# An audio tower of three layers on one core: the early addition and mid-step rows on VectorE, GpSimd's decay ahead of the input remainder, and the front end's first group moved back

## The chip, the cores and the metric

The kernel runs on one core of a Trainium2 chip. The core has five engines that work side by side and meet only through semaphores: TensorE (PE, matrix products into PSUM, with its weight loads as PEld), VectorE (DVE), ScalarE (ACT), GpSimd (POOL) and SyncE (SP, which issues the transfers). Each engine works through its own list in order. The metric is the device time of one execution in microseconds.

## The reference

The input is 64 clips of 125 frames with 256 features. Three layers follow, all in float32:

- Token layer: frames 2t and 2t+1 are joined to a row of 512; `h = tanh(pair @ Wd.T + bd)`, `y = h @ Wp.T + bp`, and a layer norm with gamma and beta. This leaves 62 rows per clip.
- Attention with 16 heads of 16 on the normalised rows: `q = x Wq`; keys and values come from a latent `(x Wk + x Wv) W_down` of 64 columns. The scores are scaled, clipped to 10000, multiplied by a decay `exp(-0.0001 |i - j|)`, clipped and put through a softmax; the heads go through `Wo` and are added to the rows.
- A feed-forward layer with four experts of 1024 on the newly normalised rows: every row runs all four with a relu, and a gate `u = sigmoid(x Wu + bu)` decides by row and step which of them are added, with weights u/i.

## The kernel before, in words

Every product is made of three: an operand is split into a rounded part (`..._hi`, a copy on ScalarE) and a remainder (`..._lo`, a subtraction on VectorE or GpSimd), and `split_product` (L984) issues hi x hi, hi x lo and lo x hi.

The rows are worked on in 32 tiles of two clips (124 rows), which make 16 pairs. One loop of 40 steps runs through all three layers as a pipeline; each engine's block has its own `step(s)`, and the order of calls in it is the order of that engine's list. In step s, PE works on

- the hidden layer of the token layer in groups of 128 columns (`hidden`, L989): four groups per step for s < FAST = 7, then two per step until step 24, named `turned[0]` (the first group) and `turned[3]`; the groups from step 7 on all use PSUM bank 5. ScalarE's `hidden` (L591) takes the tanh `hT` (L597) and the rounded copy `hT_hi` (L600), GpSimd's `hidden_lo` (L479) the remainder `hT_lo` (L484);
- the y product (`front_end`, L1004; its bias product is L1018): two tiles per step up to step 7, one per step (`ym`) in steps 9 to 26, then in bank 5 as well, so that it waits for the tanh of the step's first group. VectorE's `y_center` and `y_scale` (L833, L851) and GpSimd's `y_norm` (L473) do its norm;
- attention of tile s-4 and s-5 (`n4`, `n5`): scores L1094; VectorE clips them (L875), GpSimd multiplies by the decay (L516), VectorE takes the row maximum (L900) and subtracts it (the shift, L904), ScalarE the exponential (L681), VectorE the row sum and its inverse (L916, L919). A step later PE transposes the probabilities (L1131) and the inverse sums (L1138) and makes the product with the values (`pv`, L1162); VectorE scales the heads (`oT`, L913), ScalarE rounds (`oT_hi`, L685), GpSimd takes the remainder (`oT_lo`, L525), and PE makes the output product (`wo`). Then follow the residual addition (L925), the norm's statistics, GpSimd's power (L533) and the normalised rows `xn2` (L945), which PE transposes in the next step (L1104);
- the norm ahead of attention (`norm_pair`): in odd steps, two tiles at a time, statistics (L954, L957), GpSimd's power (L538, L540) and the rows `xn` (L963), which PE transposes at the beginning of the next, even step (L1123);
- the feed-forward layer in units: from step 8 one unit of the first expert in the middle of a step (`ua`) and one at its end (`ud`), from step DENSE = 29 on four units per step. `first_layer` and `second_layer` (L1023, L1050) are its products, `ffn_hidden` (L603) and `ffn_lo` (L791, the remainder L795) what stands between, and `add_output` (L798, the addition L806) adds a finished item of two tiles into `resid`. The second layer's first unit of an item waits for the addition of the item before, as both use the same PSUM bank.

In odd steps from 7 on, ScalarE and GpSimd also split the next pair's input (`split_x`: L567, and the remainder `x_lo`, L470). In steps 3, 4, 6, 7 and 27, 28 GpSimd makes remainders of expert weights (L489, L494) at the end of its step. After step 39 the other experts run as a plain loop over chunks of eight tiles.

The order of the lists around the change is written out by hand. On VectorE the additions of even steps stand behind the shift, the scaled heads behind them, and the statistics and `xn` near the end of the step, around `ffn_lo(ud)`. GpSimd's power for `xn` stands behind the power for `xn2`. On PE the first group stands ahead of `second_layer(ua - 1)` and `pv`, on ScalarE ahead of the exponential.

## Time and profile before

| | |
|---|---|
| median of 3 runs | 1177.32 us (1174.68 to 1177.58) |
| profiled execution | 1175.32 us |
| its span | 1173.1 us |
| PE busy | 1073.6 us, 92% |
| VectorE busy | 640.9 us, 55% |
| ScalarE busy | 625.9 us, 53% |
| GpSimd busy | 299.9 us, 26% |
| mean granted clock of PE | 0.972 |
| moved by DMA | 58.50 MB, mean 50 GB/s |

The profile cuts the span into 40 slices. Each digit is the busy share of a slice in tenths (9 is 90% or more); PEclk is the granted clock of TensorE, in tenths of full speed:

```profile
PE   4877798889888898879999999999999999999997
DVE  2546666677667677666667432324546555434433
ACT  3455665576665665557666455444444444444443
POOL 3455544355443553243212001100000000000000
PEclk8989999899999999989999999999999999999999
```

The steps of the pipeline end near 660 us, in the 23rd slice; behind that PE's row has nines alone. Busy times of PE overlap, since matrix products are pipelined: how far a stretch is from full is better read from the waits.

### The profile page before, as it was taken

The numbers are of one execution on the slowest core, as the hardware profiler recorded it, in microseconds if no ns is written. First come the engines' busy times: TensorE is split into PE (matmuls) and PEld (weight loads), VectorE is DVE, ScalarE is ACT, GpSimd is POOL, SyncE is SP. The second block draws the span as 40 slices with busy tenths as digits, with TensorE's granted clock in tenths as the row PEclk, the third lists the DMA queues.
The fourth block names the chain that finished last, engine by engine and source line by source line (L and its number), as shares of the span: only waits on it lengthen the run. The fifth ranks groups of instructions, "written<-read, shape, count | busy, mean of one in ns | idle before, by whom it ended". The sixth has DMA issues, their size and how long they took to land.

```text
span 1173.1 us, 22258 instructions
## 1 busy us (share of the span) xinstructions
PE 1073.6 (92%) x8920; PEld 996.4 (85%) x8920; DVE 640.9 (55%) x1311; ACT 625.9 (53%) x1303; POOL 299.9 (26%) x353
## 2 busy tenths in 40 slices
PE   4877798889888898879999999999999999999997
PEld 4867688889888888768989999999999999999997
DVE  2546666677667677666667432324546555434433
ACT  3455665576665665557666455444444444444443
POOL 3455544355443553243212001100000000000000
PEclk8989999899999999989999999999999999999999
DMA  5201110011110100403101121131121120112311
GB/s 170 72 18 72 36 36 30 7 36 37 36 36 2 36 19 19 143 1 108 37 19 36 36 70 36 35 116 61 36 70 36 35 70 35 54 53 62 96 53 35
DMA packets 29370, 58.50 MB, mean 50 GB/s; under 512 B 3410, under 2 KB 19540, under 8 KB 28244
## 3 DMA queue, kind: packets, MB, share of 16 engines
q1 hardware_dynamic: 29268, 57.09, 15.1%
q8 instruction: 71, 1.16, 0.4%
q14 instruction: 31, 0.25, 0.1%
HBM read 44.89 MB, written 12.19 MB: 49 GB/s over the span
## 4 chain that ended last, share of the span: by engine, by line
PE 75%; DVE 10%; POOL 6%; issue 4%; ACT 4%; DMA 0%; SPq 0%; DVEq 0%; ACTq 0%; POOLq 0%
PE psum L985 23%; PE psum L987 22%; PE psum L986 22%; PE psum L1162 1%; PE psum L1094 1%; DVE row_max L900 1%; DVE fh_lo L795 1%; DVE xn L963 1%; PE psum L1131 1%; PE psum L1173 1%; POOL h_rstd L533 1%; DVE resid L806 1%; ACT fh_hi L618 1%; PE psum L1123 1%; POOL x_lo L470 1%
## 5 line engine op out<-in xcount | busy, mean ns | idle before, releaser
L795 DVE TENSOR_TENSOR fh_lo<-psum,fh_hi 128x496 fp32r<-128x496 f32 x256 | 172.4, 673 | 346.5 <-ACT fh_hi L618 346.3
L985 PE MATMUL psum<-we_hi,fh_hi 128*128 128x256 f32 x1024 | 293.1, 286 | 36.1 <-DVE resid L806 31.2
L986 PE MATMUL psum<-we_lo,fh_hi 128*128 128x256 f32 x1024 | 291.0, 284 | 0.0
L987 PE MATMUL psum<-we_hi,fh_lo 128*128 128x256 f32 x1024 | 291.0, 284 | 0.0
L614 ACT ACTIVATE psum<-psum,b1T 128x496 f32<-128x496 f32 x168 | 108.9, 648 | 244.7 <-PE psum L987 244.7
L985 PEld LDWEIGHTS psum<-we_hi,fh_hi 128*128 128x128 f32 x1024 | 196.3, 192 | 46.7 <-issue 33.9
L985 PE MATMUL psum<-x_hi,we_hi 128*128 128x248 f32 (+1 forms) x688 | 231.3, 336 | 0.2 <-DVE fh_lo L795 0.2
L986 PE MATMUL psum<-x_lo,we_hi 128*128 128x248 f32 (+1 forms) x688 | 228.6, 332 | 0.0
L987 PE MATMUL psum<-x_hi,we_lo 128*128 128x248 f32 (+1 forms) x688 | 228.1, 332 | 0.0
L986 PEld LDWEIGHTS psum<-we_lo,fh_hi 128*128 128x128 f32 x1024 | 196.5, 192 | 6.0
L987 PEld LDWEIGHTS psum<-we_hi,fh_lo 128*128 128x128 f32 x1024 | 197.0, 192 | 0.0
L618 ACT ACTIVATE fh_hi<-psum 128x496 fp32r<-128x496 f32 x256 | 150.2, 587 | 8.2
L987 PEld LDWEIGHTS psum<-x_hi,we_lo 128*128 128x128 f32 x688 | 130.0, 189 | 13.0
L985 PEld LDWEIGHTS psum<-x_hi,we_hi 128*128 128x128 f32 x688 | 130.5, 190 | 6.7 <-DVE fh_lo L795 0.4
L986 PEld LDWEIGHTS psum<-x_lo,we_hi 128*128 128x128 f32 x688 | 130.6, 190 | 6.2
L612 ACT ACTIVATE psum<-psum,b1T 128x248 f32<-128x248 f32 x176 | 70.4, 441 | 104.3 <-PE psum L987 104.2
L494 POOL TENSOR_TENSOR we_lo<-we_raw,we_hi 128x512 fp32r<-128x512 f32 x24 | 30.7, 1289 | 305.9 <-ACT we_hi L626 305.9
L985 PE MATMUL psum<-x_hi,wdT_hi 128*128 128x248 f32 x256 | 74.2, 290 | 16.9 <-POOL x_lo L470 11.5
L516 POOL TENSOR_TENSOR probs<-probs,decay 128x992 f32<-128x992 f32 x32 | 74.6, 2331 | 41.6 <-DVE probs L875 41.6
L484 POOL TENSOR_TENSOR hT_lo<-hT,hT_hi 128x248 fp32r<-128x248 f32 x64 | 55.4, 865 | 90.5 <-ACT hT_hi L600 90.3
L986 PE MATMUL psum<-x_lo,wdT_hi 128*128 128x248 f32 x256 | 72.9, 285 | 0.0
L987 PE MATMUL psum<-x_hi,wdT_lo 128*128 128x248 f32 x256 | 72.8, 284 | 0.0
(141 smaller groups left out, 1848.4 us busy)
## 6 DMA issues: line engine op xcount, KB each, us to landing
x_hi<-x_spill SPq DMA_DIRECT2D x21, 496.0 KB, 3.5
x_lo<-x_spill SPq DMA_DIRECT2D x21, 496.0 KB, 4.5
x_raw<-in_xT_dram SPq DMA_DIRECT2D x16, 496.0 KB, 3.5
we_raw<-in_w_dram SPq DMA_DIRECT2D x6, 1024.0 KB, 7.4
x_spill<-x_hi SPq DMA_DIRECT2D x16, 248.0 KB, 2.5
x_spill<-x_lo SPq DMA_DIRECT2D x16, 248.0 KB, 2.7
out_dram<-resid SPq DMA_DIRECT2D x16, 192.0 KB
resid<-in_w_dram SPq DMA_DIRECT2D x2, 1024.0 KB, 6.8
```

Source lines behind the costliest of these rows:

```text
L470: nc.gpsimd.tensor_tensor(x_lo[:, :, :].rearrange("p k c -> p (k c)"), x_raw[:, :, :].rearrange("p k c -> p (k c)"), x_hi[:, :, :].rearran ...
L484: nc.gpsimd.tensor_tensor(hT_lo[:, p % 2, g, :, 0:S], hT[:, gi % 2, :].rearrange("p (b t) -> p b t", t=S), hT_hi[:, p % 2, g, :, 0:S].bitc ...
L494: nc.gpsimd.tensor_tensor(we_lo[e % 2][:, part(i)], we_raw[:, part(i)], we_hi[e % 2][:, part(i)].bitcast(F32), ALU.subtract).then_inc(we_l ...
L516: nc.gpsimd.tensor_tensor(probs[:, n4 % 2, :, 0:S], probs[:, n4 % 2, :, 0:S], decay[:, :].unsqueeze(1).broadcast_to([P, HEADS, S]), ALU.mu ...
L533: nc.gpsimd.tensor_tensor(h1_rstd[:, :], h1_ve[:, :], neg_half[:, 0:1], ALU.pow).then_inc(h1_rstd_ok, 1)
L612: last = nc.scalar.activation(ps_f(i)[:, PC * g:PC * (g + 1)], ps_f(i)[:, PC * g:PC * (g + 1)], ACT.Relu, bias=b1T[:, col:col + 1])
L614: last = nc.scalar.activation(ps_f(i), ps_f(i), ACT.Relu, bias=b1T[:, col:col + 1])
L618: nc.scalar.activation(fh_hi[:, i % SLOTS, :, 0:S], ps_f_clips(i), ACT.Copy).then_inc(f_hi_ok, 1)
L795: nc.vector.tensor_tensor(fh_lo[:, i % SLOTS, :, 0:S], ps_f_clips(i), fh_hi[:, i % SLOTS, :, 0:S].bitcast(F32), ALU.subtract).then_inc(f_l ...
L985: nc.tensor.matmul(dst, lhs_hi, rhs_hi, start=first, stop=False)
L986: nc.tensor.matmul(dst, lhs_hi, rhs_lo, start=False, stop=False)
L987: return nc.tensor.matmul(dst, lhs_lo, rhs_hi, start=False, stop=last)
```

## The change

Nothing is added to the work and nothing taken from it: every instruction of before is still there, once, and its waits on semaphores with it. What changes is the place of some of them in the lists:

- VectorE: in even steps from 10 to 28 the addition into `resid` moves up, ahead of `ffn_lo(ua)` and the row maximum. The statistics of the norm ahead of attention move from the step's end to the place behind the shift, and `xn` to the place behind the inverse row sums. The head scaling gets a name, `scale_heads`; up to step 7 it stands ahead of the shift, later where it was, which is now behind the statistics.
- GpSimd: from step 7 on the input remainder stands behind the decay. The power for `xn` moves up, behind `oT_lo`.
- PE and ScalarE: from step 7 on the first hidden group of a step moves back: on PE behind `pv`, on ScalarE behind the exponential.

```diff
@@ GpSimd, step(s)
-                if s and x_pair(s) is not None:
+                if 0 < s < FAST:
                     split_x(x_pair(s))
...
                     nc.gpsimd.tensor_tensor(probs[:, n4 % 2, :, 0:S], probs[:, n4 % 2, :, 0:S],
                                             decay[:, :].unsqueeze(1).broadcast_to([P, HEADS, S]), ALU.mult).then_inc(decay_ok, 1)
+                if s >= FAST and x_pair(s) is not None:
+                    split_x(x_pair(s))
                 for t in y_tiles(s)[:2]:
...
                     nc.gpsimd.tensor_tensor(oT_lo[:, :, :], oT[:, :, :], oT_hi[:, :, :].bitcast(F32), ALU.subtract).then_inc(oT_lo_ok, 1)
+                p = norm_pair(s)
+                if p is not None:
+                    pool.wait_ge(h0_mv_ok, 2 * p + 2)
+                    nc.gpsimd.tensor_tensor(h0_ve[:, :], h0_mv[:, :, 1], eps[:, :], ALU.add).then_inc(h0_ve_ok, 1)
+                    pool.wait_ge(h0_ve_ok, p + 1)
+                    nc.gpsimd.tensor_tensor(h0_rstd[:, :], h0_ve[:, :], neg_half[:, :], ALU.pow).then_inc(h0_rstd_ok, 1)
                 hidden_lo(turned[1])
...
                 hidden_lo(turned[2])
-                p = norm_pair(s)
-                if p is not None:
-                    pool.wait_ge(h0_mv_ok, 2 * p + 2)
...
                 hidden_lo(turned[3])
@@ ScalarE, step(s)
-                hidden(turned[0])
+                if s < FAST:
+                    hidden(turned[0])
...
                     nc.scalar.activation(probs[:, n4 % 2, :, 0:S], probs[:, n4 % 2, :, 0:S], ACT.Exp).then_inc(probs_ok, 1)
+                if s >= FAST:
+                    hidden(turned[0])
@@ VectorE
+            def scale_heads(n):
+                if not tile_in(n):
+                    return
+                dve.wait_ge(pv_sum, n + 1)
+                dve.wait_ge(inv_T_ok, n + 1)
+                after(dve, oT_lo_ok, n)
+                nc.vector.tensor_tensor(oT[:, :, :], ps_oT, inv_T[:, :, :], ALU.mult).then_inc(oT_ok, 1)
@@ VectorE, step(s)
+                if s < DENSE and s % 2 == 0 and s >= 10:
+                    add_output((s - 10) // 2)
                 y_center(y0)
                 ffn_lo(ua)
...
                 y_scale(y1)
+                if s <= FAST:
+                    scale_heads(n5)
                 if tile_in(n4):
                     dve.wait_ge(max_ok, n4 + 1)
...
                                             ALU.subtract).then_inc(shift_ok, 1)
+                p = norm_pair(s)
+                if p is not None:
+                    dve.wait_ge(h0_ok, 2 * p + 2)
+                    for j in range(2):
+                        nc.vector.bn_stats(h0_stats[:, j, :], tile_rows(2 * p + j)).then_inc(h0_st_ok, 1)
+                    for j in range(2):
+                        dve.wait_ge(h0_st_ok, 2 * p + j + 1)
+                        nc.vector.bn_aggr(h0_mv[:, j, :], h0_stats[:, j, :]).then_inc(h0_mv_ok, 1)
                 ffn_lo(ub)
-                if s < DENSE and s % 2 == 0 and s >= 10:
-                    add_output((s - 10) // 2)
-                if tile_in(n5):
-                    dve.wait_ge(pv_sum, n5 + 1)
...
+                if s > FAST:
+                    scale_heads(n5)
...
                     nc.vector.reciprocal(row_inv[:, :], row_sum[:, :]).then_inc(inv_ok, 1)
+                if p is not None:
+                    dve.wait_ge(h0_rstd_ok, p + 1)
+                    after(dve, xn_turned, p)
+                    for j in range(2):
+                        nc.vector.tensor_scalar(xn[:, j, :], tile_rows(2 * p + j), h0_mv[:, j, 0:1], h0_rstd[:, j:j + 1],
+                                                ALU.subtract, ALU.mult).then_inc(xn_ok, 1)
                 if s >= DENSE:
                     add_output(unit(ua)[0])
...
                 ffn_lo(uc)
                 if gate_pair(s) is not None:
                     gate_weights(gate_pair(s))
-                p = norm_pair(s)
-                if p is not None:
-                    dve.wait_ge(h0_ok, 2 * p + 2)
...
                 ffn_lo(ud)
-                if p is not None:
-                    dve.wait_ge(h0_rstd_ok, p + 1)
...
@@ PE, step(s)
-                hidden(turned[0], y_before(s + 1) if s == FAST else y_before(s))
+                if s < FAST:
+                    hidden(turned[0], 0)
                 first_layer(ub)
                 second_layer(None if ua is None else ua - 1)
...
                     last.then_inc(pv_sum, 1)
+                if s >= FAST:
+                    hidden(turned[0], y_before(s + 1) if s == FAST else y_before(s))
```

## Rows read from the trace of the kernel before

**Rows 1.** Waits of PE from 0 to 162 us: total us, times, longest us.
```profile
PE psum L1123 <- DVE xn L963: 10.3, 4, 3.6
PE psum L985 <- POOL oT_lo L525: 8.7, 4, 3.6
```

**Rows 2.** Waits of PE from 162 to 466.2 us.
```profile
PE psum L985 <- DVE resid L806: 23.6, 8, 3.0
PE psum L1123 <- DVE xn L963: 5.2, 8, 0.7
```

**Rows 3.** Waits of PE from 466.2 to 545 us.
```profile
PE psum L985 <- DVE resid L806: 7.7, 2, 4.3
PE psum L1123 <- DVE xn L963: 5.0, 2, 3.4
```

**Rows 4.** Stretches: length, busy PE, PEld, DVE, ACT, POOL (instructions), granted clock, DMA share, GB/s.
```profile
162.00:466.20 304.20, 275.49 (x2812) 257.11 (x2811) 211.77 (x460) 191.08 (x448) 140.13 (x159) 0.97 0.09 28
466.20:545.00 78.80, 61.20 (x590) 54.97 (x593) 51.28 (x110) 44.72 (x105) 29.26 (x32) 0.91 0.25 87
...
298.90:302.30 3.40, 3.40 (x44) 3.01 (x44) 1.37 (x2) 0.89 (x4) 0.42 (x1) 0.50 0.00 0
302.30:370.50 68.20, 60.99 (x621) 57.01 (x621) 49.04 (x109) 44.39 (x103) 33.28 (x38) 1.00 0.10 31
```

**Rows 5.** Timeline of step 14, PE: start, length, instruction, idle before and releaser.
```profile
252.98 1.07 PE L1094 MATMUL psum<-k_exp,q_sb 64*64 64x248 f32 x16
...
262.51 0.36 PE L985 MATMUL psum<-we_hi,fh_hi 128*128 128x256 f32 x1 [2.95 <-DVE resid L806]
...
264.11 0.65 PE L1162 MATMUL psum<-pT,v_bd 128*32 128x64 f32 x32
...
265.03 0.28 PE L1018 MATMUL psum<-bias,ones 128*128 128x256 f32 x1
266.58 0.39 PE L985 MATMUL psum<-wo_hi,oT_hi 128*128 128x256 f32 x1
...
271.67 1.07 PE L1094 MATMUL psum<-k_exp,q_sb 64*64 64x248 f32 x16
```

**Rows 6.** Timeline of step 14, the other engines.
```profile
256.38 0.68 DVE L891 TENSOR_TENSOR xnT_lo<-psum,xnT_hi 128x496 fp32r<-128x496 f32 x1
...
261.49 0.87 DVE L806 SCALAR_TENSOR_TENSOR resid<-psum,w_gate,resid 128x256 f32<-128x256 f32 x2
261.61 1.03 ACT L681 ACTIVATE probs<-probs 128x992 f32<-128x992 f32 x1 [1.01 <-DVE probs L904]
...
265.78 0.74 POOL L525 TENSOR_TENSOR oT_lo<-oT,oT_hi 128x256 fp32r<-128x256 f32 x1 [3.68 <-ACT oT_hi L685]
```

**Rows 7.** Timeline of step 15.
```profile
272.77 0.67 POOL L484 TENSOR_TENSOR hT_lo<-hT,hT_hi 128x248 fp32r<-128x248 f32 x1 [2.70 <-ACT hT_hi L600]
272.80 1.19 DVE L875 TENSOR_SCALAR probs<-psum 128x992 f32<-128x992 f32 x1 [0.27 <-PE psum L1094]
...
275.96 2.34 POOL L516 TENSOR_TENSOR probs<-probs,decay 128x992 f32<-128x992 f32 x1
...
279.06 0.47 ACT L597 ACTIVATE hT<-psum,bd_sb 128x248 f32<-128x248 f32 x1 [0.70 <-PE psum L987]
279.56 1.19 DVE L904 TENSOR_TENSOR probs<-probs,row_max 128x992 f32<-128x992 f32 x1
...
280.05 1.22 POOL L484 TENSOR_TENSOR hT_lo<-hT,hT_hi 128x248 fp32r<-128x248 f32 x1 [1.75 <-ACT hT_hi L600]
...
283.31 0.28 PE L985 MATMUL psum<-wo_hi,oT_hi 128*128 128x256 f32 x1
...
286.85 0.41 DVE L945 TENSOR_SCALAR xn<-resid,h_mv,h_rstd 128x256 f32<-128x256 f32 x1 [0.43 <-POOL h_rstd L533]
...
288.30 1.07 PE L1094 MATMUL psum<-k_exp,q_sb 64*64 64x248 f32 x16
...
288.49 0.70 POOL L540 TENSOR_TENSOR h_rstd<-h_ve,neg_half 128x2 f32<-128x2 f32 x1
```

More of the change, by code:

```diff
@@ L534, in step @@
                 hidden_lo(turned[2])
-                p = norm_pair(s)
-                if p is not None:
-                    pool.wait_ge(h0_mv_ok, 2 * p + 2)
-                    nc.gpsimd.tensor_tensor(h0_ve[:, :], h0_mv[:, :, 1], eps[:, :], ALU.add).then_inc(h0_ve_ok, 1)
-                    pool.wait_ge(h0_ve_ok, p + 1)
-                    nc.gpsimd.tensor_tensor(h0_rstd[:, :], h0_ve[:, :], neg_half[:, :], ALU.pow).then_inc(h0_rstd_ok, 1)
                 hidden_lo(turned[3])
@@ L905, in step @@
                                             ALU.subtract).then_inc(shift_ok, 1)
-                ffn_lo(ub)
-                if s < DENSE and s % 2 == 0 and s >= 10:
-                    add_output((s - 10) // 2)
-                if tile_in(n5):
-                    dve.wait_ge(pv_sum, n5 + 1)
-                    dve.wait_ge(inv_T_ok, n5 + 1)
-                    after(dve, oT_lo_ok, n5)
-                    nc.vector.tensor_tensor(oT[:, :, :], ps_oT, inv_T[:, :, :], ALU.mult).then_inc(oT_ok, 1)
+                p = norm_pair(s)
[6 more added lines that the diff above has]
+                        nc.vector.bn_aggr(h0_mv[:, j, :], h0_stats[:, j, :]).then_inc(h0_mv_ok, 1)
+                ffn_lo(ub)
+                if s > FAST:
+                    scale_heads(n5)
                 if tile_in(n4):
@@ L949, in step @@
                     gate_weights(gate_pair(s))
-                p = norm_pair(s)
-                if p is not None:
-                    dve.wait_ge(h0_ok, 2 * p + 2)
-                    for j in range(2):
-                        nc.vector.bn_stats(h0_stats[:, j, :], tile_rows(2 * p + j)).then_inc(h0_st_ok, 1)
-                    for j in range(2):
-                        dve.wait_ge(h0_st_ok, 2 * p + j + 1)
-                        nc.vector.bn_aggr(h0_mv[:, j, :], h0_stats[:, j, :]).then_inc(h0_mv_ok, 1)
-                ffn_lo(ud)
-                if p is not None:
-                    dve.wait_ge(h0_rstd_ok, p + 1)
-                    after(dve, xn_turned, p)
-                    for j in range(2):
-                        nc.vector.tensor_scalar(xn[:, j, :], tile_rows(2 * p + j), h0_mv[:, j, 0:1], h0_rstd[:, j:j + 1],
-                                                ALU.subtract, ALU.mult).then_inc(xn_ok, 1)
+                ffn_lo(ud)
             split_wd(0)
```

## The prediction

> **What bounds the kernel now.** I read the page's busy times and its 40 slices first: TensorE (PE) is the busiest engine, and after 660 us it has hardly a gap, so the change can only pay before that. Then I took the table of waits for PE alone, cut at the places where the steps change character. From 0 to 162 us (steps 0 to 8, the steps below FAST and two more) PE waits 10.3 us in four waits for the normalised rows `xn`, and 8.7 us in four waits for `oT_lo` [rows 1]. From 162 to 466 us (steps 9 to 25, eight pairs of an odd and an even step and one odd step more) there are only two kinds: eight waits of about 3 us for the addition into `resid` (L806), 23.6 us, and eight short ones for `xn`, 5.2 us [rows 2]. From 466 to 545 us it is again those two, 7.7 and 5.0 us [rows 3]. Third, the table of stretches: the granted clock is 0.97 in the middle stretch and 0.91 in the late one, and right behind one of the 3 us waits a stretch stands at 0.50, that is at 1.2 GHz [rows 4]. So a wait is paid twice, as idle time and, after some of them, as slow matrix products. The middle loses up to 0.03 x 304 = 9 us that way, the last stretch 0.09 x 79 = 7 us.
>
> The profiled execution took 1175.32 us (span 1173.1 and 2.2 around it); the median of the runs shown is 1177.32, 2.0 above it. I sum against the profiled one and add the 2.0 at the end. A difference of 0.3% (3.5 us) is about what a measurement of this kernel can tell from no change.
>
> **The change part by part, middle stretch, even step.** Step 14 starts at 252.98 and the next at 271.67: 18.69 us [rows 5]. It holds 2.95 us of waiting for the addition and 5.2 / 8 = 0.65 us for `xn` [rows 2], so 15.1 us without them. What is late next?
>
> The addition moves up behind `xnT_lo`, which ends at 257.06 [rows 6]. Without the `xn` wait all of this comes 0.65 earlier, at 256.4; two additions of together 0.87 end at 257.3. The second layer's product, which needs them, was ready at 262.51 - 2.95 = 259.56 behind the first group of the hidden layer; in the new order the group comes later (12 products; the 13 of the y product take 266.58 - 265.03 = 1.55 [rows 5], so 1.5), and it is ready at 259.56 - 1.5 - 0.65 = 257.4. Addition: no wait, 0.2 at most.
>
> The second layer then takes 1.6 (262.51 to 264.11 [rows 5]), so the `pv` product starts at 259.0 and the moved group, 0.6 behind it, ends near 261.1. Here a new wait appears. ScalarE now has the exponential ahead of the group's tanh. The exponential started at 261.61 after waiting for the shift [rows 6], so now at 260.96, and ends at 262.0; the tanh takes 0.47 [rows 7] and ends at 262.5. The y product writes the same PSUM bank (5) as the group and has to wait for that tanh; PE would be ready for it at 261.35: the group's start at 259.6, its 1.5, and the value product between, 0.3 (of the 0.92 from `pv` to the y product [rows 5], 0.6 are `pv`). New wait: 1.1 us. Behind the tanh stand its rounded copy, the group's remainder on GpSimd and `oT_lo`. From a tanh's start to its remainder's start it is 280.05 - 279.06 = 0.99, the remainder alone 0.67 [rows 7], `oT_lo` 0.74 [rows 6]: 262.0 + 0.99 + 0.67 + 0.74 = 264.4. The y product (1.55) ends PE's cover at 264.1, so the attention's output product waits 0.3 us more. From that product to the next step's start it was 271.67 - 266.58 = 5.1 [rows 5]. New even step: 264.4 + 5.1 - 252.98 = 16.6 us, 2.1 less. Bounds: 15.1 if the ScalarE queue has slack that I do not see, and 18.7 if the tanh is 2 us later than this.
>
> **Odd step.** Step 15 runs from 271.67 to 288.30, 16.63 us, with no wait on PE. GpSimd now takes the decay first. The clip ends at 273.99, so the decay (2.34) runs from 274.1 to 276.4 and the input remainder (as long) from 276.4 to 278.8 [rows 7]; the group was done when its tanh began at 279.06 [rows 7], so it started near 277.5; behind second layer and `pv` it begins 1.6 + 0.6 later, near 279.7, so the remainder is covered with 0.9 to spare, and without that cover it would cost PE one for one. The row maximum no longer waits for a decay that ended at 278.30 [rows 7]; the shift starts near 278.5 instead of 279.56 (an estimate: the wait was about 1 us). There it meets the input remainder: in this step the remainder of a group that started inside the shift took 1.22 and ended 0.52 after the shift's end, against 0.67 alone [rows 7], so one of them stops while the other runs. I take 0.25 of waiting for the shift, which then ends near 279.95, the exponential at 281.0. The tanh waits for its group instead (281.1) and ends at 281.6, before the y product needs it at 281.8. `oT_lo`: 281.1 + 0.99 + 0.67 + 0.74 = 283.5 against a product that was due at 283.31: 0.2 to 0.4 us of new wait; I take 0.4.
>
> The Trainium skill (SBUF — State Buffer, section "Who interferes with whom") says that VectorE with two SBUF inputs and a reading GpSimd contend for one port pair, and that whoever issues first holds it for the whole instruction. The trace agrees (1.22 against 0.67). By that rule the new order costs these 0.25 us in each odd step; if the two shared the port, the sum below would be 2 us lower.
>
> The moved statistics and `xn` on VectorE. The statistics (two passes over 256 columns, like `xn2`'s 0.41 [rows 7], and two short aggregates: estimated at 1 us) now stand ahead of the head scaling; the scaled heads wait for the exponential on ScalarE anyhow, so this is hidden. `xn` waits for GpSimd's power, which now stands behind `oT_lo`: 283.5 + 0.2 + 0.70 [rows 7] = 284.4, and two instructions of 0.41 later, at 285.2, VectorE takes up the y statistics. They could have begun when the y product ended, which the start of the next product at 283.31 marks within 0.2, so they are 1.7 us late, and behind them the residual addition and `xn2`. `xn2` ended at 287.26 [rows 7], so now near 289.0; PE transposes it 1.0 us after the next start, at 289.7. Hidden with 0.7 us to spare; beyond that each microsecond costs PE one. Bounds for the odd step: 16.63 and, if GpSimd is 2 us later, 18.3.
>
> Sum of the middle: eight pairs x (0.4 - 2.1) = -13.6. Of the clock's 9 us I take back 8: a pair then has 1.8 us of waiting in three pieces instead of 3.6 in two close to each other. Bounds: 0 and -9. Together **-21.6**.
>
> **Early steps.** The longest `xn` wait, 3.6 us [rows 1], goes nearly whole, and with it the slow products behind it: -4.9. Of the others little is won: in steps 4 to 8 GpSimd is the chain (input remainder, decay, y power, weight remainders), and what PE gains at the transposes it waits out at the next tanh or at `oT_lo`; -0.8 in step 4. The 8.7 us for `oT_lo` stay. The head scaling ahead of the shift lengthens the chain to the exponential by one short multiply, 0.43 as for one of the two additions [rows 6], in steps 5 and 6: +0.9. In step 7 the group's tanh and copy come in front of `oT_hi` as well: 0.99 + 0.43 = +1.4. Sum **-3.4**; bounds +3 (nothing won) and -11 (all `xn` waits).
>
> **Last steps before 545 us.** 7.7 + 5.0 = 12.7 us of waiting [rows 3] and up to 7 of clock [rows 4]. In steps 26 and 28 there is no hidden group, and in 28 no y product either, between `pv` and the output product, so the chain decay, shift, exponential, `oT_lo` ends bare there, and in steps 28 and 29 GpSimd enters with the weight remainders. In step 29 `xn` stands ahead of the dense addition and delays it by a microsecond or two. I take 60% of the 12.7: **-7.5**; bounds +2 and -19.8.
>
> Total -21.6 - 3.4 - 7.5 = -32.5: 1175.3 - 32.5 = 1142.8, plus 2.0 is about **1144 us**.
>
> **The rivals.**
> 1. *The clock falls all the same.* The new waits are smaller but every step has some. Then the middle gives -13.6 alone, the early part -2 and the late one -4: 1158. For it: slow stretches follow waits [rows 4]. Against: the 68 us behind that slow stretch hold two pairs with 3.6 us of waiting each and stand at 1.00 [rows 4].
> 2. *No new waits.* The tanh is not held and `oT_lo` is covered: the middle gives 28.8 [rows 2] and 8 of clock, the total is about -48: 1129. Against: the exponential waited for the shift already.
> 3. *The bank is the new bound (slower).* One mechanism: the moved group's tanh, queued behind the exponential, releases bank 5 to the y product in the 16 steps from 9 to 24, and each microsecond by which it is later than worked out is a microsecond of PE there. The whole gain is gone at 32.5 / 16 = 2.0 us per step; at 3 us it is +15.5, 1193. That would take a shift that is stopped by a whole GpSimd product (2.3 us) in every step; in even steps GpSimd has none to run then.
> 4. *VectorE's queue closes in odd steps.* `xn` waiting for the power holds the y statistics, the residual addition and `xn2`. With 3 us more, 2.3 beyond the spare 0.7, in eight odd steps: 18 us given back, 1163. For it: VectorE works in order and the wait is new there. Against: the spare, and that the end of the odd step loses its two tasks.
>
> **How the numbers follow.** Forecast 0.60, rival 1 0.15, rival 2 0.12, rival 3 0.06, rival 4 0.07. The forecast's own range, from the step bounds at half their width, is 1134 to 1152; to leave out no more than 2 in 10 I reach to rivals 1 and 2 and give 1129 to 1161. Slower by over 0.3%: rival 3, 0.06. Within 0.3%: 0.04, from the far ends of rivals 1 and 4. Faster: 0.90.
>
> **What would show it.** In the waits for PE the addition L806 should be gone before 466 us and `xn` L963 almost everywhere; in their place a wait of the y product (L1018) for ScalarE's tanh, about 1 us in even steps, and `oT_lo` with some tenths per step. Even steps near 16.6, odd ones near 17.0; a mean clock of 0.99 or more in the middle. A wait of the addition that remains, even steps above 18, or odd steps above 18 would prove the sum wrong.

## The result and the profile after

The changed kernel takes 1148.72 us (median of 4 runs, 1147.96 to 1151.42) beside 1176.12 us of the kernel before on the same chip (4 runs, 1174.68 to 1177.58): a ratio of 0.9771, with a 95% interval of 0.9749 to 0.9794. Faster, by 27 us. The forecast was 1144. The profiled execution took 1151.42 us, 2.7 above its median, while that of before lies 0.8 below its own; of the 23.9 us between these two, each stretch of the kernel has its part, read from the first product of the scores in each step:

| stretch | forecast | before | after | difference |
|---|---|---|---|---|
| start to step 9 | -3.4 | 161.98 | 166.31 | +4.3 |
| steps 9 to 24 | -21.6 | 290.26 | 266.30 | -24.0 |
| steps 25 to 29 | -7.5 | 92.09 | 87.79 | -4.3 |
| step 30 to the end | 0 | | | 0.0 |

The waits for PE (total us, times, longest us), first from 0 to 162 us, then to 441, then to 521 us:

```profile
PE psum L997 <- POOL oT_lo L527: 14.3, 4, 3.9
...
PE psum L997 <- ACT hT L599: 4.0, 1, 4.0
...
PE psum L1030 <- ACT hT L599: 8.5, 8, 1.1
...
PE psum L997 <- POOL oT_lo L527: 9.9, 4, 5.4
PE psum L997 <- issue: 1.6, 1, 1.6
```

The middle line is the core of it: the 23.6 us for the addition and the 5.2 us for `xn` [rows 2] are gone, and one wait of 1.1 us for the tanh stands in each even step instead. In the early steps `xn` [rows 1] is gone too, but `oT_lo` went from 8.7 to 14.3 us, and the last line is, by its time, step 29's wait for the dense addition (the profile names no releaser). The table of stretches of the same execution (length, busy PE, PEld, DVE, ACT, POOL, granted clock, DMA share, GB/s), cut at the steps 4, 5, 9, 25 and 30:

```profile
61.50:80.00 18.50, 12.43 (x96) 11.21 (x96) 8.39 (x14) 8.81 (x21) 11.12 (x12) 0.87 0.09 28
80.00:166.30 86.30, 68.52 (x605) 62.74 (x604) 45.94 (x99) 45.11 (x105) 44.33 (x54) 0.85 0.11 37
166.30:432.60 266.30, 257.56 (x2657) 238.37 (x2656) 197.54 (x440) 180.38 (x425) 122.48 (x152) 1.00 0.10 30
432.60:520.40 87.80, 73.98 (x729) 67.32 (x728) 58.76 (x129) 54.79 (x129) 34.55 (x39) 0.92 0.24 84
```

The middle now runs at a clock of 1.00 (0.97 before [rows 4]); the early steps stand at 0.85. One even step (14) of after, in order of time (start, length, engine, instruction, idle before and releaser), the answer to [rows 5, 6]:

```profile
249.98 1.07 PE L1106 MATMUL psum<-k_exp,q_sb 64*64 64x248 f32 x16
...
253.13 0.87 DVE L811 SCALAR_TENSOR_TENSOR resid<-psum,w_gate,resid 128x256 f32<-128x256 f32 x2
...
254.15 0.36 PE L997 MATMUL psum<-we_hi,fh_hi 128*128 128x256 f32 x1
...
256.52 1.19 DVE L921 TENSOR_TENSOR probs<-probs,row_max 128x992 f32<-128x992 f32 x1
...
257.74 1.03 ACT L684 ACTIVATE probs<-probs 128x992 f32<-128x992 f32 x1 [1.81 <-DVE probs L921]
...
258.68 0.45 ACT L599 ACTIVATE hT<-psum,bd_sb 128x248 f32<-128x248 f32 x1
...
259.28 0.35 PE L1030 MATMUL psum<-bias,ones 128*128 128x256 f32 x1 [1.06 <-ACT hT L599]
...
260.27 0.75 POOL L527 TENSOR_TENSOR oT_lo<-oT,oT_hi 128x256 fp32r<-128x256 f32 x1
...
261.07 0.39 PE L997 MATMUL psum<-wo_hi,oT_hi 128*128 128x256 f32 x1
```

The addition ends at 254.00, just before the product that needs it at 254.15. The group's last product is issued at 257.71, but its tanh starts only at 258.68, as the exponential ends on ScalarE; the y product, ready at 258.2, waits for bank 5. The next step starts at 266.15: 16.17 us.

### The profile page after: what moved, and what is told of

Its sections match the earlier page's. It is cut to its first block, busy times and chain, and to the rows that moved or that the text cites. A ratio compares the mean times of both kernels' runs of the same rounds, so it can differ in the third digit from the quotient of the medians.

```text
span 1149.3 us, 22258 instructions
## 1 busy us (share of the span) xinstructions
PE 1074.3 (93%) x8920; PEld 995.0 (87%) x8920; DVE 631.6 (55%) x1311; ACT 625.6 (54%) x1303; POOL 286.8 (25%) x353
## 4 chain that ended last, share of the span: by engine, by line
PE 78%; DVE 8%; POOL 6%; ACT 4%; issue 3%; DMA 0%; SPq 0%; DVEq 0%; ACTq 0%; POOLq 0%
PE psum L997 25%; PE psum L998 23%; PE psum L999 23%; PE psum L1106 2%; DVE probs L921 2%; POOL probs L516 1%; DVE row_max L915 1%; PE psum L1143 1%; DVE fh_lo L800 1%; POOL x_lo L470 1%; ACT hT L599 1%; POOL we_lo L494 1%; POOL we_lo L489 1%; PE psum L1116 1%; PE psum L1175 1%
## 5 line engine op out<-in xcount | busy, mean ns | idle before, releaser
L997 PE MATMUL psum<-x_hi,wdT_hi 128*128 128x248 f32 x256 | 77.9, 304 | 19.9 <-POOL x_lo L470 13.0
L484 POOL TENSOR_TENSOR hT_lo<-hT,hT_hi 128x248 fp32r<-128x248 f32 x64 | 43.4, 679 | 146.6 <-ACT hT_hi L602 146.2
L998 PE MATMUL psum<-x_lo,wdT_hi 128*128 128x248 f32 x256 | 75.3, 294 | 0.0
```

Source lines behind the costliest of these rows:

```text
L484: nc.gpsimd.tensor_tensor(hT_lo[:, p % 2, g, :, 0:S], hT[:, gi % 2, :].rearrange("p (b t) -> p b t", t=S), hT_hi[:, p % 2, g, :, 0:S].bitc ...
L997: nc.tensor.matmul(dst, lhs_hi, rhs_hi, start=first, stop=False)
L998: nc.tensor.matmul(dst, lhs_hi, rhs_lo, start=False, stop=False)
```

## Experiments

All ratios are to the kernel before on the same chip, with 95% intervals.

**The addition late again.** `add_output` back behind the shift.

```diff
-                add_output((s - 10) // 2)   # behind xnT_lo
                 ...                         # row maximum, shift, statistics
                 ffn_lo(ub)
+                add_output((s - 10) // 2)
```

> The changed kernel with one thing undone: VectorE's early addition (L811) stands again behind the shift and ahead of the head scaling, in the even steps 10 to 28; the normalisation's early place, the decay ahead of the input remainder and the group's later place stay. Theory (the addition was the wait that ended last in the even steps, and VectorE's order alone made it late): in the changed kernel's even steps the shift ends at 257.7 on its step's clock (step that starts at 249.98) and the second layer that needs the addition starts at 254.15; an addition of 0.87 behind the shift holds it to 258.6, so PE waits about 4.4 us there, the 1.07 us wait for the tanh shrinks to about 0.3, and an even step gets about 3.7 us longer: eight steps give +29, steps 26 and 28 another +3 to +6, and stretches at 1.2 GHz come back: together +30 to +45 us, about as slow as the kernel before or slower. Rival (it is worth only what the old waits were worth less the new one, 2.95 - 1.07 = 1.9 us per step): +15 us. Second rival (the decay's new place alone brings the shift and with it the addition early enough): under +8 us.

1.0246 (1.0220 to 1.0272): 1204 us, 2.5% slower than the kernel before. Waits for PE in the middle (steps 9 to 24):

```profile
PE psum L997 <- DVE resid L811: 34.6, 8, 4.3
PE psum L1030 <- ACT hT L599: 3.3, 8, 0.4
```

The theory's 4.4 and 0.3 us came as 4.3 and 0.4. Its sum was too small: the even steps are 21.2 to 22.7 us, not 19.9, as stretches at 1.2 GHz follow the waits. Without the addition's move the other parts make the kernel worse: PE reaches the second layer earlier, with the group no longer ahead of it, and waits 4.3 us there instead of 2.95.

**The normalisation late again.** Statistics, power and `xn` back at the end of the odd step.

> The changed kernel with one thing undone: statistics and rows xn of the normalisation (L927, L930, L944) on VectorE and their power on GpSimd stand again at the end of the odd step, the rest stays changed. Theory (xn is late by itself, as before): in an odd step of the middle xn would end near 251.6 on a clock on which PE asks for it at 251.3, so 0.3 to 0.7 us of waiting come back in each of eight steps (+2.4 to +5.6), 3 to 5 us in step 2, and 1 to 4 us in the late steps, less what step 29 gains (xn ahead of its dense addition, 1 to 2): +7 to +15 us in all. Rival (xn was hidden once the addition was early, and its wait in VectorE's queue costs as much as it saves): within 2 us of the changed kernel.

0.9823 (0.9797 to 0.9848), 0.5% above the changed kernel (6 us), just under the theory's range; against the second measurement of the changed kernel (0.9789, below) it is 4 us, and the intervals meet. The profile is clearer. In the middle:

```profile
PE psum L1030 <- ACT hT L599: 8.8, 8, 1.1
PE psum L1135 <- DVE xn L975: 4.3, 8, 0.5
```

The eight waits for `xn` came back at 0.53 each, and steps 9 to 24 take 272.4 us instead of 266.3. In step 29 the late place is better: 21.10 us against 24.40. So the early normalisation is worth some 6 us in the middle and costs 3.3 at one place.

**The head scaling late again in steps 5 to 7.**

> The changed kernel with one thing undone: in steps 5 to 7 the scaling of the heads (L870) stands behind the shift again instead of ahead of it. Theory (the 7.7 us by which the early steps came out worse than forecast come from GpSimd's chain of decay, y power, shift, exponential and oT_lo, in which the scaling is only one link): each of the three steps is shorter by that link, 0.42 us, up to twice that where PE's products behind it run at 1.2 GHz: -1 to -2.5 us. Rival (the scaling's place is what lengthened the steps 5 to 7 by 0.6, 2.6 and 3.9 us and drew the three stretches of 6.8 us at 1.2 GHz there): -5 to -8 us.

0.9767 (0.9744 to 0.9789): not to be told from the changed kernel. In its profile steps 5 to 7 are 64.04 us against 67.33 and, in the second profile of the changed kernel (below), 68.16. Of the 3.3 us between the first two, 0.8 are PE's waits (13.0 against 13.8) and 2.4 its busy time (51.1 against 53.5, at a clock of 0.88 against 0.83). So the link itself is worth 0.8 us, near the theory's 1; whether the clock's part belongs to it, one profile does not show. The rival's -5 to -8 is not there.

**The group at its old place again.**

```diff
-                if s < FAST:
-                    hidden(turned[0], 0)
+                hidden(turned[0], 0 if s < FAST else ...)   # PE, ahead of the second layer
-                if s >= FAST:
-                    hidden(turned[0])
+                hidden(turned[0])                           # ScalarE, ahead of the exponential
```

> The changed kernel with one thing undone: the front end's first group (its products on PE, its tanh and copy on ScalarE) stands at its old place in all steps, ahead of the second layer and of the exponential; the decay stays ahead of the input remainder. Theory (the group's move pays only where the input remainder is late): in the odd steps PE asks for the remainder at 238.7 on a clock on which it ends at 239.94, a wait of about 1.2 us in each of eight; in the even steps the 1.07 us wait for the tanh goes and the step is about 0.85 shorter; step 7 waits some 2 us longer for the y rows L853 with the head products behind it, step 8 is 1 to 1.5 shorter. Sum: +3 (1.2 x 8 - 0.85 x 8) to +8 us. Rival (the new wait for the tanh is a pure loss, and odd steps have slack for the remainder): -7 to -9 us.

0.9777 (0.9753 to 0.9802), no difference; the theory's sum (+3 to +8) was too high, the rival's too low. In the middle both terms came as the theory has them:

```profile
PE psum L997 <- POOL x_lo L470: 9.5, 8, 1.2
PE psum L997 <- POOL oT_lo L527: 2.3, 8, 0.3
```

The odd step is 18.03 instead of 17.1, as the group waits 1.2 us for the input remainder; the even step is 15.06 instead of 16.17. The move buys in odd steps what it loses in even ones, and the wait in odd steps is there only because the decay goes first.

**Heads ahead of the exponential, in steps 5 to 8 and from step 26.** ScalarE rounds the heads, and VectorE scales them, before the softmax work; in steps 7 and 8 GpSimd also takes `oT_lo` ahead of the first group's remainder.

```diff
+                if s <= FAST + 1 or s >= 26:
+                    scale_heads(n5)        # VectorE, ahead of the row maximum
+                if s <= FAST + 1 or s >= 26:
+                    round_heads(n5)        # ScalarE: oT_hi, ahead of the exponential
+                if s in (FAST, FAST + 1):
+                    hidden_lo(turned[0])   # GpSimd, behind oT_lo
```

> The changed kernel with the attention heads served first in steps 5 to 8 and from step 26 on: VectorE scales the heads (L870) ahead of the row maximum, ScalarE rounds them (L690) ahead of the exponential, and in steps 7 and 8 GpSimd takes oT_lo ahead of the group's remainder. Steps 9 to 25 are the changed kernel's. Theory (the early waits for oT_lo, 3.05, 3.57, 3.83 and 3.88 us, and the late ones, 1.27, 1.65, 5.42 and 1.54 us, stand only because the rounded heads queue on ScalarE behind an exponential that waits for the shift): in steps 7 and 8 they go whole, in 5 and 6 about half stays as a wait for the second group's tanh, which still stands behind the exponential (1.3 and 1.9 us), in step 28 some 1.5 us stay; idle time -11 early and -8 late, and of the stretches at 1.2 GHz there 4 to 12 us come back: -20 to -31 us against the changed kernel, a ratio to the kernel before of 0.950 to 0.961. Rival (oT_lo is late by GpSimd's own queue: weight remainders, input remainder, decay): 0 to -5 us, a ratio of 0.973 or more.

0.9890 (0.9869 to 0.9911): 1.2% worse, where the theory wanted 2% better. By stretches the theory is right in the early steps and wrong in the late ones. Steps 5 to 8 take 73.3 us instead of 86.3, and no wait for `oT_lo` is left in them:

```profile
80.00:153.30 73.30, 62.97 (x609) 56.55 (x608) 44.12 (x91) 44.32 (x103) 43.95 (x54) 0.92 0.13 43
```

From 421 to 620 us, however (four of seven lines):

```profile
PE psum L1006 <- issue: 7.1, 3, 2.7
PE psum L1006 <- DVE resid L820: 6.9, 3, 2.3
PE psum L1125 <- DVE xn L980: 5.1, 3, 2.4
PE psum L1152 <- DVE probs L897: 4.8, 1, 4.8
```

Each dense step from 30 on became 3 us longer. VectorE's rows of step 30 show why:

```profile
522.61 0.42 DVE L879 TENSOR_TENSOR oT<-psum,inv_T 128x256 f32<-128x256 f32 x1 [2.36 <-PE psum L1184]
...
527.85 0.79 DVE L820 SCALAR_TENSOR_TENSOR resid<-psum,w_gate,resid 128x256 f32<-128x256 f32 x2
```

The scaling now waits 2.36 us for PE's head products with the row maximum, the shift and the dense addition queued behind it, and PE waits for that addition.

**The addition alone**, on the kernel before.

> The kernel before with one part of the change alone: the early addition on VectorE in the even steps 10 to 28; input remainder ahead of the decay, the group ahead of the second layer, the normalisation late, all as before. Theory (in the middle the addition is the whole gain, and the group's later place costs the even step 1.1 us and the odd one 0.45): even steps 15.1 + 0.65 of waiting for xn = 15.7, odd steps 16.6, a pair 32.3 to 32.4 against 33.3 of the changed kernel and 36.0 before; against the kernel before -26 to -31 in the middle with the clock, -3 to -8 in the late steps, 0 in the early ones: -30 to -39 us, a ratio of 0.967 to 0.974, as fast as the whole change or faster. Rival (the parts need one another: without the decay's earlier place and the group's later one the shift or the input remainder hold the even step): -15 to -24 us, a ratio of 0.980 to 0.987, slower than the whole change.

0.9674 (0.9646 to 0.9702): 1141 us. One line moved is faster than the whole change; the intervals do not meet. The middle:

```profile
PE psum L1123 <- DVE xn L963: 5.2, 8, 0.7
PE psum L985 <- POOL oT_lo L525: 2.2, 8, 0.3
```

Its pair is 16.6 + 15.92 = 32.5 us against 33.3 of the changed kernel. The span is 10.4 us shorter than that of after: 6.0 of it in steps 9 to 24 (260.3 against 266.3), 2.8 in steps 25 to 29 (85.0 against 87.8), 1.6 before step 9.

**The changed kernel a second time.**

> The changed kernel itself, a second time, beside the two below. Theory (what the profile showed is the kernel's own): even steps of the middle 16.2, odd ones 17.1 us, ratio 0.973 to 0.981; of the early steps 5 to 8, which were 85.9 us together with four stretches at 1.2 GHz, the idle time comes again as it was, while the stretches need not fall on the same places: within 3 us of that sum. Rival (the long early stretches at 1.2 GHz belong to the change): the same four stretches in the same steps, the sum within 0.5 us.

0.9789 (0.9767 to 0.9811), with pairs of 33.3 us again. Steps 5 to 8 took 87.1 us; in the first profile, by the starts of the steps, 86.3 (the 85.9 above was misread). The two sums are 0.9 us apart, within the theory's 3 and not the rival's 0.5. The clock of the early steps is again 0.85, with stretches at 1.2 GHz in the same steps, as the rival has it; so it is in the run with the addition late, whose code up to step 9 is the changed kernel's (86.1 us at 0.85). But the run with the addition alone, whose code up to step 9 is that of the kernel before, reached step 9 at 164.72 us, not 161.98. Kernel before, then that run:

```profile
82.40:162.00 79.60, 62.58 (x609) 56.73 (x608) 47.48 (x99) 45.95 (x108) 45.50 (x54) 0.94 0.12 40
```

```profile
82.10:164.70 82.60, 66.46 (x606) 60.90 (x604) 45.35 (x99) 46.26 (x108) 44.67 (x54) 0.88 0.11 38
```

The same instructions, 3.0 us apart, with PE busy 3.9 us longer at a clock of 0.88 against 0.94. Against that second execution the changed kernel's early steps are 1.6 and 0.8 us late, not 4.3.

**The normalisation alone**, on the kernel before.

> The kernel before with one part of the change alone: the statistics and rows xn of the normalisation on VectorE and their power on GpSimd at the early places in the odd steps. Theory (in the middle the wait for the addition ends last, so what PE gains at the transposes of xn it waits out at L811): the eight waits for xn, 0.65 each, vanish, the eight for the addition grow from 2.95 to about 3.6, and a pair of steps stays at 36 us; the early steps win the wait of step 2 (3.6 us, some 3 after what follows), the late ones 0 to 3: -3 to -6 us in all, a ratio of 0.995 to 0.998. Rival (the parts add up): another -5 in the middle and some clock with it, -10 to -14 us, a ratio of 0.988 to 0.992.

0.9996 (0.9982 to 1.0011): no change in time. In the middle the wait for the addition did not grow, against the theory:

```profile
PE psum L985 <- DVE resid L806: 23.6, 8, 3.0
```

This is the line of before [rows 2] to the digit, with the `xn` line gone. VectorE's rows say why: in step 14 of the kernel before, `xn` runs ahead of the clip, which starts 1.95 us after the step's first scores (254.93 and 252.98); with `xn` done early it starts 1.14 after them (248.69 and 247.55), and shift and addition come as much earlier. In step 28 the theory holds: a wait of 3.4 us for `xn` goes, and the one for the addition grows from 3.4 to 7.7. In the profile steps 9 to 24 are 4.5 us shorter, and step 29 gives 3.3 back. The median shows nothing of the rest; the profiled execution is the shortest of twelve. The mean granted clock of these twelve is 0.961 to 0.967, with a median of 0.963, against a median of 0.973 in the seventeen executions of the kernel before beside them. A hundredth of the clock over 1175 us is up to 12 us of products (an estimate, as if PE were busy throughout), so the clock can have taken back what the waits gave; with a trace of one execution alone this is not shown.

**Towards a faster kernel.** Three attempts put the lessons together, all with the early addition and the early normalisation. The first takes the heads first, the exponential behind the second group's tanh in steps 4 to 6, the y power ahead of the decay up to step 7, and the group at its old place in even steps; `xn` stands behind the dense addition from step 29, and up to step 7 PE's scores wait for the clip of the tile before. The second has the group and the input remainder at their old places throughout.

> Towards a faster kernel: the run with the heads first, and with it: in steps 4 to 6 the exponential behind the second group's tanh; in steps 1 to 7 GpSimd takes the first tile's y power ahead of the decay, and in step 7 the input remainder ahead of both; in even steps from 8 on the group at its old place (ahead of second layer and exponential); in step 29 and later xn behind the dense addition. Theory: -20 to -31 from the heads, -4 from step 4's tanh wait, -3 from the second groups' tanh waits in steps 5 and 6, -1 to -2 in step 7 (its y row wait of 2.31), -8.9 from eight even steps (16.17 to 15.06), -1 to -2 in step 29: -37 to -50 us against the changed kernel, 1098 to 1111 us, a ratio to the kernel before of 0.934 to 0.946. Rival (the early steps are bound by GpSimd's sum of work, so the waits only change place): -15 to -25, a ratio of 0.955 to 0.965.

> The combined kernel of the run before it with two parts of the change undone in all steps: the input remainder ahead of the decay, and the front end's group at its old place. Theory (these two parts brought nothing: with the input remainder first the group waits for nothing and the odd step is 16.6 as before instead of 17.1): 8 x 0.45 = -3.6 us and up to 1 in step 8 against the combined kernel, a ratio lower by 0.003 to 0.004. Rival (the decay's earlier place is what brings shift, exponential and oT_lo, and xn behind them, in time): odd steps of 17.3 to 18, or xn waits of 0.5 us in the even ones: +2 to +7 us, a ratio higher by 0.002 to 0.006.

0.9822 (0.9801 to 0.9843) and 0.9850 (0.9825 to 0.9875): both above the changed kernel's, as both carry the heads-first order of the dense steps with it: the first reaches step 25 at 412.5 us, 20 ahead of the changed kernel (432.6), and what stands behind that gives 25 back. In the middle the pairs are 32.1 and 31.8 us, as forecast. The later exponential only moved a wait: the 4.0 us for the tanh in step 4 went, and 5.1 us for `hT_lo` stand at the start of step 5:

```profile
PE psum L1053 <- POOL hT_lo L484: 5.7, 2, 5.1
```

The second attempt reached step 10 almost 6 us later than the first, with waits of 3.7 us at the scores of step 8 and 3.3 us for `fh_lo` in step 9 and a stretch at 1.2 GHz behind it; what began that was not followed up.

The third keeps what paid: heads first in steps 5 to 8 only, the group and the input remainder at their old places from step 9, the normalisation at its old place from step 29.

> A kernel put together from what the runs showed, on the changed kernel: heads first in steps 5 to 8 alone; from step 9 on the input remainder ahead of the decay and the group at its old place, ahead of second layer and exponential; the normalisation early up to step 28 and at its old place from step 29. Theory: -11.5 us in the early steps; pairs of 31.8 us in the middle (16.7 + 15.06, as the combined kernel with the group at its old place had them) against 33.3: eight times 1.5, -12; about -3 in step 29: -23 to -29 us against the changed kernel, 1119 to 1126 us, a ratio to the kernel before of 0.951 to 0.958, and faster than the addition alone. Rival (early gains come back as waits in steps 8 and 9 when the group stands at its old place there, and late ones with the clock): -12 to -18 us, a ratio of 0.961 to 0.967, no better than the addition alone.

0.9569 (0.9547 to 0.9592): 1125 us, faster than both kernels and than the addition alone. Middle, waits and stretch:

```profile
PE psum L1026 <- POOL oT_lo L527: 2.3, 8, 0.3
...
152.80:408.40 255.60, 252.10 (x2657) 236.65 (x2656) 198.48 (x447) 181.76 (x426) 133.38 (x153) 1.00 0.10 31
```

PE is busy for 252.1 of 255.6 us: waits are left for 3.5 us, and another order of the lists has no more than that to win there.

> The best kernel so far (heads first in steps 5 to 8, the group and the input remainder at their old places from step 9, the normalisation late from step 29) with the heads first in steps 26 and 28 too, and there, so that VectorE's queue doesn't hold the residual rows for the exponential, the row sum and its reciprocal behind xn2. Theory (the 1.27 us wait in step 26, and the 5.42 us wait for oT_lo in step 28 with the stretch of 6.83 us at 1.2 GHz behind it, come from the heads' place behind the exponential, and the earlier try gave them back because the row sum held xn2): -1 in step 26, -3 to -4 of idle time and -1 to -3 of clock in step 28, -4 to -8 us in all, a ratio to the kernel before of 0.950 to 0.954. Rival (the later reciprocal, or a decay held by the weight remainders on GpSimd, gives the time back in steps 27 and 29): within 2 us of the best kernel, 0.955 to 0.959.

0.9544 (0.9521 to 0.9566): the interval meets that of the run before, and the spans are 1121.5 and 1121.6 us. The 5.4 us wait in step 28 shrank to 1.5, and steps 27 and 29 took the gain back; from 408 to 493 us:

```profile
PE psum L1032 <- DVE fh_lo L815: 4.7, 3, 3.1
PE psum L1032 <- POOL oT_lo L527: 3.0, 3, 1.5
PE psum L1178 <- DVE probs L903: 2.5, 1, 2.5
```

## Why the prediction was right, and where it was not

- *The addition without a wait in the even step*: right. With it late again PE waits 4.3 us per step; alone it gives more than the whole change.
- *The new wait for the tanh, 1.1 us*: right, 1.06 to 1.08 in each of eight steps, for the reason given (the tanh starts as the exponential ends). Even steps are 16.2 us (forecast 16.6; its own terms, 264.4 + 5.1 - 252.98, give 16.5). The exponential starts 7.76 after the step's start, 0.2 earlier than worked out, and of the 0.3 for `oT_lo` 0.16 came: it ends at 261.02, the output product starts at 261.07, 0.28 behind the last of the y product instead of 0.12, too short a wait for the list.
- *The odd step, +0.4*: 17.1 against 16.6, right in size, and in part by luck. The forecast put all of it on `oT_lo`; that gave 0.18, again too short for the list: from the y product's first product to the output product it takes 1.61, 1.43 before, and `oT_lo` ends at 278.13, just ahead of the output product at 278.18. The rest is small losses that the forecast did not ask for: the moved group takes 1.49 instead of 1.38, the output product 0.82 instead of 0.71, and so on. `xn2` of step 13 ends at 250.21, and PE turns it at 250.98: a spare of 0.8, forecast 0.7.
- *The collision of shift and input remainder, 0.25*: too high, and without a part in the sum.

```profile
270.83 2.35 POOL L470 TENSOR_TENSOR x_lo<-x_raw,x_hi 128x992 fp32r<-128x992 f32 x1
...
272.94 1.29 DVE L921 TENSOR_TENSOR probs<-probs,row_max 128x992 f32<-128x992 f32 x1
```

  The shift begins 0.24 before the remainder ends, and is 0.10 longer than its 1.19 elsewhere. By the rule of the Trainium skill (SBUF — State Buffer, section "Who interferes with whom") as the prediction read it, the whole 0.24 would be lost; here the row decides, 0.10 (the last section has longer overlaps). Either way nothing follows for the step: the exponential ends at 275.30, and the tanh waits for its group until 275.76. The prediction's own working had this too (281.0 against 281.1), so the 2 us by which a shared port was to lower its sum do not come out of it.
- *The clock in the middle, -8*: right. Pairs without a stretch at 1.2 GHz went from 18.68 + 16.63 to 16.18 + 17.1, 2.0 us each or 16 in eight; the other 8 of the 24.0 are those stretches.
- *Early steps, -3.4*: the step that failed, and in sign against the profile of before: +4.3. Steps 0 to 3 gave 2.8 of the 4.9, step 4 lost 0.5 where 0.8 was to be won, and steps 5 to 8 lost 6.7 where 2.3 was put. The stretches above divide these 6.7: PE's waits grew from 17.0 (79.6 - 62.6) to 17.8 us (86.3 - 68.5), and its busy time by 5.9, at a clock of 0.85 instead of 0.94. So the main fault is a clock term that the forecast left out behind step 4, the mechanism of its rival 1; in the one profile at hand these steps stood at 0.94, and the same code ran at 0.88 in the run with the addition alone.

  Among the waits, "the 8.7 us for `oT_lo` stay" is wrong: they became 14.3, as the rounded heads queue on ScalarE behind the exponential, and what PE gains at the transposes is waited out there. That it is waited out was forecast; where it goes, the heads-first run shows: with the heads scaled and rounded ahead of the softmax work (and `oT_lo` ahead of the group's remainder in steps 7 and 8) these steps become 13 us shorter, 7.5 of them waits. In step 7, where 1.4 was put for the moved group, the wait for `oT_lo` went from 0.45 to 3.83 us, 3.4 more, while another wait of that step shrank by 0.6. The head scaling was the link that the forecast took it for: 0.8 us of waiting in three steps, where 0.9 had been put.
- *Last steps, -7.5*: right in mechanism, mis-sized. Step 28 is bare, as written, with a wait of 5.4 us for `oT_lo`. Step 29, where `xn` was to delay the dense addition by "a microsecond or two", takes 24.4 us instead of 21.1; these rows of the changed kernel show the delay:

```profile
510.79 0.25 DVE L939 RECIPROCAL row_inv<-row_sum 128x16 f32<-128x16 f32 x1
511.88 0.73 DVE L944 TENSOR_SCALAR xn<-resid,h_mv,h_rstd 128x256 f32<-128x256 f32 x2 [0.84 <-POOL h_rstd L533]
512.53 0.87 DVE L811 SCALAR_TENSOR_TENSOR resid<-psum,w_gate,resid 128x256 f32<-128x256 f32 x2
...
513.50 0.55 PE L997 MATMUL psum<-we_hi,fh_hi 128*128 128x256 f32 x1 [1.56 <-issue]
```

  `xn` waits 0.84 us for GpSimd's power and takes 0.73, and the dense addition, which with the normalisation late follows the reciprocal at once, starts at 512.53 instead of some 511.0. So the delay is the 1.5 us that was forecast, and PE's waits in the step grow by 1.0 only (3.1 against 2.1). The other 2.3 are PE's busy time (21.3 against 19.0), in a stretch of 6.8 us at 1.2 GHz that starts at 512.2, in this wait. The stretch stands in step 29 in both profiles of the changed kernel and in that of the normalisation alone, and in none of the kernel before, the addition alone and the normalisation late, where the step is 21.1 us.

The total came nearer to the forecast than its parts: the early and the last steps missed by 7.7 and 3.2 us on the same side, the middle gave 2.4 more than was put, and the gain by the medians is 3.5 larger than by the two profiled executions.

What the forecast did not ask is what each part is worth by itself. It priced the bundle, found it faster, and so did not see that the decay's and the group's new places cost 0.4 us in each odd and 1.1 us in each even step of the middle and buy nothing there: with the addition early and the input remainder first, the group waits for nothing at its old place (pairs of 16.7 + 15.06 = 31.8 us against 33.3). The decay's place was taken back only together with the group's, never by itself.

## What to carry to other kernels

When a change has several parts, price each one alone against the wait that ends last, before the sum: here one moved line was worth 3.3% and the bundle around it gave 1% back. Ahead of moving an instruction in a list that runs in order, look at what it waits for itself: an early place is a gain only if its own input is there by then (the addition), and a loss for all that is queued behind it if not (the head scaling in the dense steps, `xn` ahead of the dense addition). A forecast for a stretch with waits in every step has to carry the clock as an uncertainty of its own: the same instructions were 3 us apart, and the largest miss here was a clock term that had been left out.

## What the runs showed of the hardware

Two things had not been expected. The granted clock of the early steps, with the same instructions and 17.0 and 16.1 us of waiting, was 0.94 in one execution and 0.88 in another (4 us of PE's busy time). The five executions of the addition alone took 1135 to 1142 us, at mean clocks of 0.987 to 0.979.

And the collision of VectorE and GpSimd costs the same from both sides in these runs: whichever starts second loses the whole overlap but for about 0.14 us. In the changed kernel the shift overlapped a running input remainder by 0.24 us and lost 0.10. In the first attempt at a faster kernel the overlap was 0.81 us in step 9, and the shift took 1.85 us instead of 1.19, 0.66 lost:

```profile
160.47 2.33 POOL L470 TENSOR_TENSOR x_lo<-x_raw,x_hi 128x992 fp32r<-128x992 f32 x1
161.99 1.85 DVE L938 TENSOR_TENSOR probs<-probs,row_max 128x992 f32<-128x992 f32 x1
```

The other way round, in the kernel of 1125 us, a group's remainder that began 0.29 after the start of a shift overlapped it by 0.90 and took 1.43 us instead of 0.67, 0.76 lost, while the shift kept its 1.19:

```profile
241.00 1.19 DVE L936 TENSOR_TENSOR probs<-probs,row_max 128x992 f32<-128x992 f32 x1
241.29 1.43 POOL L484 TENSOR_TENSOR hT_lo<-hT,hT_hi 128x248 fp32r<-128x248 f32 x1 [2.09 <-ACT hT_hi L610]
```
